# The first attention's closing: layer norm applied by ScalarE from a factor and a shift per row

**Profiler page.** How to read it: one execution, slowest core, us unless ns; L and a number is a source line. 1 busy time by engine, 2 the same in 40 slices (tenths; PEclk the granted TensorE clock), 3 DMA queues, 4 the chain that set the end, 5 groups by cost and what they waited for, 6 DMA issues and landing times. The chain is left out here.

```text
span 1599.2 us, 32358 instructions
## 1 busy us (share of the span) xinstructions
PE 1436.1 (90%) x11404; PEld 911.8 (57%) x11405; DVE 1003.4 (63%) x2364; ACT 742.2 (46%) x1136; POOL 361.5 (23%) x414
## 2 busy tenths in 40 slices
PE   5858999999999997939999578999989689999997
PEld 3612333333333324928999545767865459999984
DVE  6877999999999922763343556555534744444437
ACT  3667888888888895223333122112123323333321
POOL 6540000000000000003545350000000226666640
PEclk9988999999999998959999889988999789999999
DMA  3650111111111004502111120000003302111126
GB/s 92 199 157 1 41 41 41 41 41 41 41 41 41 2 1 128 175 19 70 46 42 47 52 72 1 11 11 14 18 11 99 99 21 59 59 57 59 55 73 210
DMA packets 67242, 93.17 MB, mean 58 GB/s; under 512 B 12245, under 2 KB 52376, under 8 KB 66120
## 3 DMA queue, kind: packets, MB, share of 16 engines
q1 hardware_dynamic: 54856, 66.67, 14.5%
q0 software_dynamic: 12288, 25.18, 5.6%
HBM read 61.82 MB, written 29.98 MB: 57 GB/s over the span
## 5 line engine op out<-in xcount | busy, mean ns | idle before, releaser
L622 DVE TENSOR_REDUCE sa_half_max<-psum 128x1 f32<-128x512 f32 x680 | 421.5, 682 | 23.2 <-PE psum L780 22.1
L682 ACT ACTIVATE sa_probs<-psum 128x1024 f32<-128x1024 f32 x384 | 372.1, 1021 | 81.4 <-PE psum L764 79.6
L803 PE MATMUL psum<-sa_probs,sa_v_ext 128*32 128x512 f32 x1536 | 205.4, 607 | 0.6 <-ACT sa_probs L682 0.6
L1737 PE MATMUL psum<-ex_xt,ex_w_a 128*128 128x128 f32 x1504 | 183.7, 280 | 0.0
L1607 DVE TENSOR_TENSOR ex_g<-ex_silu,psum 128x384 f32<-128x384 f32 (+1 forms) x112 | 67.2, 600 | 182.7 <-PE psum L1737 180.9
L1737 PEld LDWEIGHTS psum<-ex_xt,ex_w_a 128*128 128x128 f32 x1504 | 173.1, 193 | 7.0 <-issue 0.4
L760 PE MATMUL psum<-q_main,k_main 64*128 64x512 bf16 x768 | 150.2, 381 | 4.7 <-DVE sa_half_max L644 2.2
L1480 POOL DMA_INDIRECT ex_x<-x_tokens,ex_tokens x112 | 109.8, 980 | 178.8 <-PE psum L1714 157.9
L764 PE MATMUL psum<-q_rest,k_rest 33*128 33x512 bf16 x768 | 150.2, 381 | 0.0
L780 PE MATMUL psum<-k_main,q_main 64*128 64x512 bf16 x680 | 149.0, 386 | 0.0
L780 PEld LDWEIGHTS psum<-k_main,q_main 64*128 64x128 bf16 x680 | 48.8, 93 | 175.4 <-DVE sa_half_max L622 138.7
(11 more groups left out here) (303 smaller groups left out, 2117.3 us busy)
## 6 DMA issues: line engine op xcount, KB each, us to landing
attn<-y_rows SPq DMA_DIRECT2D x24, 384.0 KB, 4.4
qk_parts<-qk_split SPq DMA_DIRECT2D x16, 384.0 KB, 3.0
q_main<-qk_parts SPq DMA_DIRECT2D x96, 64.0 KB, 2.2
k_main<-qk_parts SPq DMA_DIRECT2D x96, 64.0 KB, 2.2
qk_parts<-qk_split SPq DMA_DIRECT2D x16, 192.0 KB, 3.7
q_rest<-qk_parts SPq DMA_DIRECT2D x48, 64.0 KB, 2.2
k_rest<-qk_parts SPq DMA_DIRECT2D x48, 64.0 KB, 2.2
w_e_down<-e_down SPq DMA_DIRECT2D x1, 3072.0 KB, 33.4
```

The source lines that it names most:

```text
L622: nc.vector.tensor_reduce(half_max[:, n % NG, hd, qt, half:half + 1], ps[:, 4 + r, :], AX.X, ALU.max).then_inc(ring_free[r], 1)
L682: nc.scalar.activation(probs[:, st % 2, 2 * pair:2 * pair + 2, :], ps[:, 2 * pair:2 * pair + 2, :], ACT.Exp, scale=SCALE0).then_inc(exp_do ...
L803: last = nc.tensor.matmul(ps[hd * W:(hd + 1) * W, OUT, :], v_ext[:, g, kt, hd, :], probs[:, st % 2, hd, :], start=(kt == 0), stop=(kt == T ...
L1737: last = nc.tensor.matmul(ps[:, bank + u, c * P:(c + 1) * P], w_a[:, u, v, c * P:(c + 1) * P], xt[:, u, v, :], start=False, stop=True, ski ...
```

**Starting point.**

| what | value |
|---|---|
| median of 3 runs | 1603.31 us (1598.75 to 1610.7) |
| the profiled execution: its time, its span | 1601.61 us, 1599.2 us |
| TensorE, VectorE, ScalarE busy over the span | 1436.1, 1003.4, 742.2 us |
| closing stage, 652 to 665 us: TensorE, VectorE, ScalarE busy, granted clock | 13.00, 10.91, 3.71 of 13.00 us, 1.00 |
| closing stage, 665 to 673 us: TensorE, VectorE, ScalarE busy, granted clock | 8.00, 5.49, 1.85 of 8.00 us, 0.79 |

**Task.**

```python
def _layernorm(x, axis=-1, eps=1e-05):
    m = jnp.mean(x, axis=axis, keepdims=True)
    v = jnp.var(x, axis=axis, keepdims=True)
    return (x - m) / jnp.sqrt(v + eps)

h = _L0_tok_ref(x, L0_tok_weight)
h = h + _L0_attn_ref(_layernorm(h, axis=-1), ...)      # attn.reshape(b, n, f) @ W_out + b_out
h = h + _L0_ffn_ref(_layernorm(h, axis=-1), ...)       # first: softmax(hidden_states @ router_w + router_b)
...
```

**Change tried.** In this stage alone, VectorE no longer writes the normalised rows. It works out `factor` = 1/std as before, then `shift` = -mean x factor in two more small instructions, and signals ScalarE. ScalarE, after the square root, makes the rows of each tile as `factor * h + shift` with an Identity activation, and signals TensorE and the store. `layer_norm_apply` stays as it is for the other layer norms.

```diff
+def layer_norm_factors(nc, link, mv, var_eps, std, factor, shift):
+
+    link(nc.vector.reciprocal(factor, std))
+    link(nc.vector.tensor_tensor(factor, factor, var_eps, ALU.mult))
+    link(nc.vector.tensor_tensor(factor, factor, std, ALU.add))
+    link(nc.vector.tensor_scalar(factor, factor, 0.5, None, ALU.mult))
+    link(nc.vector.reciprocal(factor, factor))
+    link(nc.vector.tensor_tensor(shift, mv[:, :, 0], factor, ALU.mult))
+    return nc.vector.tensor_scalar(shift, shift, -1.0, None, ALU.mult)
...
                 dve.wait_ge(std_done, START + c + 1)
-                layer_norm_apply(nc, link, tiles, attn[:, tiles_of(c), :], mv[:, u], var_eps[:, u], std[:, u],
-                                 tmp[:, u]).then_inc(x2_done, 1)
+                layer_norm_factors(nc, link, mv[:, u], var_eps[:, u], std[:, u], factor[:, u], shift[:, u]
+                                   ).then_inc(factors, 1)
                 if c:
                     copy_logits(c - 1)
...
+            def normalise(c):
+                act.wait_ge(factors, START + c + 1)
+                for j in range(CT):
+                    last = nc.scalar.activation(attn[:, c * CT + j, :], h[:, c * CT + j, :], ACT.Identity,
+                                                bias=shift[:, c % 2, j:j + 1], scale=factor[:, c % 2, j:j + 1])
+                last.then_inc(x2_done, 1)
...
                 nc.scalar.activation(std[:, c % 2], var_eps[:, c % 2], ACT.Sqrt).then_inc(std_done, 1)
+                normalise(c)
             copy_x2(CHUNKS - 1)
```

More of the change, by code:

```diff
@@ L878, in close_attention @@
         std = sb("std", [P, 2, CT])
-        tmp = sb("tmp", [P, 2, CT])
+        factor = sb("factor", [P, 2, CT])
+        shift = sb("shift", [P, 2, CT])
+        factors = new_sem("ca_factors")
         weights = s.out_weights
@@ L2501 @@
                                     "differences", "plain", "relus", "joined", "rows_turned", "rows_taken")],)
-CLOSE = (["ca_" + n for n in ("ones", "chain", "rows_ps", "rows_act", "out_ps", "var", "std", "x2", "x2_ps", "x2_act",
+CLOSE = (["ca_" + n for n in ("ones", "chain", "factors", "rows_ps", "rows_act", "out_ps", "var", "std", "x2", "x2_ps", "x2_act",
                               "x2_dve", "logits_ps", "logits", "added")],)
```

**Effect.** The edit hardly moved the run time (+0.31%).

| | before | after |
|---|---|---|
| median | 1605.53 us | 1610.15 us |
| ratio, 95% interval | | 1.0031 (1.0020 to 1.0043) |
| span of the profiled execution | 1599.2 us | 1607.7 us |
| closing stage: from ScalarE's first copy of transposed rows to the routing's exponential | 68.85 us | 73.40 us |

The kernel became slower by 0.0031 x 1605.53 = 5.0 us (3.2 to 6.9), which is small and clear of the scatter. A second profile of each kernel gives 68.75 and 73.87 us for the stage, so the closing stage alone grew by 4.6 and 5.1 us. The other 4 us between the two spans arise behind it, in stretches that the change doesn't touch; experiment 5 looks at those.

A forecast was written before the change was run, and what follows sets the result against it. The prediction took a VectorE-TensorE ring, with TensorE itself full, to bound the closing stage. About 0.4 us in five steady turns plus 0.5 us in the last chunk add 2 to 3 us: 1606 us, range 1599 to 1613.

The forecast's parts named there:

- its sum: Closing stage: 0.4 us in about five steady turns plus 0.5 us in the last chunk, 2 to 3 us of 1603.
- the ring: Closing stage, steady turns: VectorE normalises a chunk, TensorE transposes it, VectorE needs the transposes before the next chunk's statistics.
- the small slack: Closing stage: VectorE's rows end at 663.67 us, full TensorE begins their transposes at 663.80, so about 0.1 us spare.
- the two instructions at 0.4 us: Closing stage, VectorE: two more small instructions cost about 0.2 us each, so 0.4 us more per chunk.
- the short hand-over: Closing stage, VectorE to ScalarE: short, as ScalarE's Sqrt starts 0.03 us after VectorE's variance ends.
- VectorE's saved time returns nothing: Closing stage: the 1.25 us taken off VectorE gain nothing, because it then waits for the transposes.
- The strongest other way: Closing stage, ScalarE: two 1.28 us table loads in each of eight chunks add 20.5 us, about 1624; slower by over 1%: 0.06.
- the four activations: Closing stage, ScalarE: four Identity activations of 192 columns take 1.2 to 1.5 us, about what VectorE took.
- the turns at a lower clock: Closing stage: the delay costs nothing in the one or two turns where TensorE is slowed by its clock.
- the last chunk: End of the closing stage: TensorE already waits 2.31 us for these rows, so the whole 0.5 us delay counts.

The follow-up runs named there:

- experiment 5: On one chip, against the kernel before: the change again, ratio 1.0044; the change with its shift made by one instruction, 1.0034; the kernel before itself, 0.9993.

**Why the forecast held, and where its sum fell short.**

**The main cause.** The change made the kernel slower by 5.0 us (ratio 1.0031, 1.0020 to 1.0043) because the normalised rows come later on a chain that sets the end of each turn in the closing stage: VectorE works out the factor, the rows are written, TensorE transposes them, VectorE copies the result before it starts on the next chunk's statistics. A turn is here one chunk, from one copy of transposed normalised rows to the next. Two more small VectorE instructions (0.40 us) and four activations of 1.86 us in place of four VectorE instructions of 1.25 us stretch a turn at full clock from 6.33 to 7.15 us: 1.0 us more on the chain, less the 0.18 us that it had to spare. The closing stage grew by 4.6 us in one pair of profiles and 5.1 us in another. With the two small instructions kept and half of the rows written by VectorE beside ScalarE, the turn was 6.33 us again and the ratio 0.9997 (0.9980 to 1.0015).

**Right: the ring and the small slack.** The forecast said that VectorE and TensorE are almost level, with about 0.1 us to spare. With the two shift instructions alone added to VectorE, and ScalarE left as it was, the turn was 6.55 us against 6.33, so 0.18 of their 0.40 us found slack. With the statistics taken ahead of the copy and the router's logits computed a chunk later, which cuts the ring, the changed kernel's turn fell to 6.54 us.

**Right: the two instructions at 0.4 us, the short hand-over.** The two small VectorE instructions for the shift took 0.41 us (664.93 to 665.34 us). ScalarE starts 0.04 us after VectorE's last one ends; with the shift left out the turn was 6.75 us, 0.40 us under the change's.

**Right: VectorE's saved time returns nothing.** VectorE's busy time in a full-clock turn fell by about 0.8 us, and it waited in its place: for transposed rows 11.2 us in the stage, against 4.8 us before.

**Right: no table reload.** The strongest other way was that Identity and Sqrt evict each other's table. There was one load in the whole stage, as before, with 32 Identity activations among eight Sqrts. The Trainium skill, ScalarE: Activation LUTs, Table sets: the hidden batching unit, says that cheap functions such as identity are in every set; the trace agrees.

**Mis-sized: the four activations.** The forecast took 1.2 to 1.5 us for the four, "about what VectorE took", by scaling down an activation of 512 columns that cost 0.69 us. They took 1.86 us. An activation's time is mostly not in its columns: with constant scale and bias one of 192 columns took 350 ns, with a scale per row 443 ns, with both per row 535 ns, while one of 768 columns with both took 1027 ns. The activation used as the yardstick had one operand per row, these have two, and each is paid once per instruction. The rows came 1.0 us later (0.41 + 0.61) and not 0.5, and a turn thus grew by 0.82 us and not by 0.4.

**Left out: the first chunk.** The forecast put nothing there. TensorE already waited 0.94 us for the first chunk's rows before, so nothing could hide the delay: the first copy of transposed rows came 1.2 us later in the stage. 1.0 us of it is the longer way from the square root to the written rows (3.53 us against 2.51); the transposes behind it took 1.2 us in both kernels, and the other 0.2 us lie ahead of the square root. In the second pair of profiles that copy came 1.5 us later, as these transposes, at a mean granted clock of 0.62, took another 0.6 us.

**Half right: the turns at a lower clock.** The forecast let one or two turns hide the delay because TensorE's clock is lower there. The kernel before had two such turns of 8.0 us at a mean granted clock of 0.79 in both profiles, the changed kernel one in each. So it was their number that gave something back: in the first pair of profiles the seven turns together grew by 51.78 - 48.41 = 3.37 us and not by 7 x 0.82 = 5.7.

**The whole time.** The forecast of 1606 us lay 4 us under the measured 1610.15 and its range held it. About half of that distance is the kernel before, whose median moved from 1603.31 us to 1605.53 us with more repeats. For the rest, the forecast had added 2 to 3 us and the stage grew by 4.6 us in the first pair of profiles: 1.2 us up to the first copy, where the forecast had nothing; 2.4 us in the next six turns, where it had about 2; and 1.0 us in the last chunk, where it had 0.5. That the six turns came out so near is partly luck, since the growth of each was twice the forecast's and one turn fewer ran at the lower clock.

**What to carry to other kernels.**

Before work is moved to an idle engine, see whether its result lies on a chain that closes from one turn to the next: there the latency of the new path counts, not how busy the engines are, and a few tenths of a microsecond of slack are soon spent. Price an instruction by its fixed part and, on ScalarE, its per-row operands and not by scaling a wider one; here four activations of 192 columns cost 1.86 us where one of 768 cost 1.03 us. If such work has to be shared, give half to each engine (here the tiles split two and two cost nothing, ratio 0.9997, 0.9980 to 1.0015), or reorder so that the chain no longer closes. A new order has to be followed through the last turn too: on the kernel before, taking the statistics ahead of the copy and the logits a chunk later shortened the steady turn from 6.33 to 6.15 us, but put 3.4 us of logits ahead of the last transposes, and the whole time stayed (ratio 0.9999, 0.9988 to 1.0010).

**What the runs showed of the hardware that was not expected.**

- The price of a per-row operand on ScalarE is 92 to 93 ns, and the same for scale and bias (350 ns with both constant, 443 ns with a scale per row, 535 ns with both per row, for 192 columns).
- ScalarE and VectorE wrote neighbouring tiles of one buffer at the same time with no loss: 0.98 us for two activations, 0.66 us for two VectorE instructions.
- The same program met a lower granted clock in different turns from one execution to the next. With the shift made by one instruction, the first turn took 10.87 us at a mean of 0.56 in one profile and 7.34 us at 0.84 in the other; with the activations' bias held constant it took 10.82 us at 0.56 in the one profile there is. The kernel before had 8.0 us at 0.79 in its first and fifth turn in one profile and in its second and fifth in the other. TensorE was busy throughout in all of these turns. What decides in which turn the clock falls was not found.
